# A decoder layer with a streamed weight ring: whole chunks loaded in pairs

### What is the reference?

```python
def reference(x, ctx, mask, w1, w2, b2, sparse_mask, bias, ln_w, w_q, w_k, w_v, w_out, W, b, lora):
    x = x + gelu(layernorm(x) @ ((w1 @ w2.T) * sparse_mask) + b2)      # a 512x512 mix
    h = rmsnorm(layernorm(x)) * ln_w
    q, k, v = h @ w_q.T, ctx @ w_k.T, ctx @ w_v.T                        # 32 heads of 128
    p = softmax(where(mask, q @ k.T + bias, -inf))                       # per head, 128x128
    x = x + (p @ v).reshape(128, 4096) @ w_out.T
    n = layernorm(x)
    return x + n @ W.T + b + lora(n)
```

### What does the change do?

The host lays the first 30 chunks out as 15 pairs, in which each partition has the 8 KB of the first chunk and then the 8 KB of the second in one run. SyncE loads a pair with one transfer of 2 MB into two neighbouring ring slots, with one semaphore for each pair of slots (6 in place of 12). Before it writes a pair of slots again it waits until both have been used, and TensorE waits for the pair's semaphore before it uses either chunk. The last two chunks are still loaded in quarters.

```diff
--- before.py
+++ after.py
@@ -46,18 +46,18 @@
     return order
 
 
-def build(nc, x, keep_mask, w12, sparse_mask, b2, stream, ctx_tail, ctx_all, bias_tail, bias_all, ln_weight,
+def build(nc, x, keep_mask, w12, sparse_mask, b2, pairs, last_pair, ctx_tail, ctx_all, bias_tail, bias_all, ln_weight,
           ffn_weight, ffn_bias, lora_a, lora_b, lora_starts, batch_index, out, lora_rank):
     S, D = x.shape
     DC = D // P
     HEADS = bias_all.shape[1] // P
     CHUNKS = HEADS // 4
-    CHUNK = stream.shape[2]
+    CHUNK = last_pair.shape[2]
     RANKS = lora_a.shape[0]
     N_STARTS = lora_starts.shape[0]
     ORDER = stream_order(CHUNKS)
     assert S == P and D == 512 and CHUNK == 4 * D and RANKS <= P // 2
-    assert stream.shape[0] == len(ORDER) == 4 * CHUNKS
+    assert 2 * pairs.shape[0] + 2 == len(ORDER) == 4 * CHUNKS
 
     fast = Plan(keys=TAIL, heads=4, per_chunk=1, units=CHUNKS, lag=2, prob_slots=3)
     full = Plan(keys=P, heads=1, per_chunk=4, units=HEADS, lag=8, prob_slots=9)
@@ -145,7 +145,7 @@
         x_in, sp_in, keep_in, small_in, lora_in = sem("x_in"), sem("sp_in"), sem("keep_in"), sem("small_in"), sem("lora_in")
         ctx_in, bias_in, ffn_w_in = sem("ctx_in"), sem("bias_in"), sem("ffn_w_in")
         full_ctx_in, full_bias_in = sem("full_ctx_in"), sem("full_bias_in")
-        weights_in = [sem(f"weights_in{i}") for i in range(RING)]
+        weights_in = [sem(f"weights_in{i}") for i in range(RING // 2)]
         last_in = [[sem(f"last_in{w}_{c}") for c in range(DC)] for w in range(2)]
         out_stored = sem("out_stored")
 
@@ -233,17 +233,18 @@
             sp.dma_start(ctx_tail_sb[:].rearrange("p c k -> p (c k)"), ctx_tail).then_inc(ctx_in, 16)
             sp.dma_start(ffn_w[:].rearrange("p c t -> p (c t)"), ffn_weight).then_inc(ffn_w_in, 16)
             for n in range(len(ORDER)):
-                if n >= RING:
-
+                if n < len(ORDER) - 2 and n % 2 == 0:
+                    if n >= RING:
+
+                        sp.wait_ge(chunk_used, n - RING + 2)
+                    pair = weights[:, n % RING:n % RING + 2, :].rearrange("p n w -> p (n w)")
+                    sp.dma_start(pair, pairs[n // 2]).then_inc(weights_in[n % RING // 2], 16)
+                elif n >= len(ORDER) - 2:
                     sp.wait_ge(chunk_used, n - RING + 1)
-                if n < len(ORDER) - 2:
-                    sp.dma_start(weights[:, n % RING, :], stream[n]).then_inc(weights_in[n % RING], 16)
-                else:
-
                     for c in range(DC):
                         quarter = slice(c * D, (c + 1) * D)
                         sp.dma_start(weights[:, n % RING, quarter],
-                                     stream[n][:, quarter]).then_inc(last_in[n - len(ORDER)][c], 16)
+                                     last_pair[n - len(ORDER) + 2][:, quarter]).then_inc(last_in[n - len(ORDER)][c], 16)
                 if n == 0:
                     sp.dma_start(bias_of[fast], bias_tail).then_inc(bias_in, 16)
             for i in range(2):
@@ -628,7 +629,7 @@
 
                 at = place(kind, n)
                 if at < len(ORDER) - 2:
-                    pe.wait_ge(weights_in[at % RING], 16 * (at // RING + 1))
+                    pe.wait_ge(weights_in[at % RING // 2], 16 * (at // RING + 1))
                 else:
                     for c in range(DC):
                         if quarter is None or quarter == c:
@@ -890,6 +891,9 @@
         "lora_a": lora_a.reshape(ranks, D), "lora_b": lora_b.transpose(0, 2, 1).reshape(ranks, D),
         "lora_starts": a(L0_ffn_lora_start_indices),
     }
+    chunks_of = shared.pop("stream")
+    shared["pairs"] = chunks_of[:-2].reshape(-1, 2, P, 4 * D).transpose(0, 2, 1, 3).reshape(-1, P, 8 * D)
+    shared["last_pair"] = chunks_of[-2:]
     shared = {n: np.ascontiguousarray(v) for n, v in shared.items()}
     in_maps = []
     for b in range(CORES):
```

### What does the profiler show before the change?

The page is one execution under the profiler, slowest core; times in us unless marked ns, Lnnn a source line. Parts: engine busy times, 40 slices in busy tenths (PEclk is TensorE's granted clock), DMA queues, the critical chain, the costliest instruction groups (busy, mean ns, idle before and its releaser), DMA issues.

```text
span 134.4 us, 2347 instructions; the slowest of 8 cores (130.7 to 134.4 us)
## 1 busy us (share of the span) xinstructions
PE 99.3 (74%) x976; PEld 58.6 (44%) x976; DVE 41.6 (31%) x118; ACT 27.8 (21%) x69; POOL 14.5 (11%) x32
## 2 busy tenths in 40 slices
PE   0199999999710578759698998849335996869991
PEld 0134444333210442618274948419020753736690
DVE  0040126129095013254353242522200252310252
ACT  0311100141146000131322132311300221223320
POOL 3020010001668600000000000000000000000050
PEclk9999999999975557999999999999995599999999
DMA  3989999999999999999999999999999999993002
GB/s 83 246 249 322 360 338 296 340 314 334 339 341 327 341 329 363 332 319 327 339 349 327 336 344 329 353 322 322 341 336 300 351 349 301 280 278 142 11 0 78
DMA packets 8162, 39.28 MB, mean 292 GB/s; under 512 B 1394, under 2 KB 1778, under 8 KB 4180
## 3 DMA queue, kind: packets, MB, share of 16 engines
q1 hardware_dynamic: 7440, 38.87, 87.9%
q10 hardware_dynamic: 708, 0.22, 0.9%
HBM read 38.82 MB, written 0.26 MB: 291 GB/s over the span
## 4 chain that ended last, share of the span: by engine, by line
DMA 46%; issue 24%; PE 17%; DVE 5%; POOL 3%; ACT 2%; DVEq 0%; SPq 0%; POOLq 0%
DMA weights<-stream 41%; PE bank L679 6%; DMA x_rows<-x 5%; PE bank L714 4%; PE bank L730 2%; PE bank L573 2%; PE bank L775 2%; POOL numbers L266 1%; DVE g_rows L511 1%; ACT g_turned L385 1%; PE bank L651 1%; ACT norm_rows L356 1%; DVE numbers L441 1%; DVE residual L559 0%; DVE k_rows L495 0%
## 5 line engine op out<-in xcount | busy, mean ns | idle before, releaser
L679 PE MATMUL bank<-weights,ctx_tail_sb 128*32 128x128 f32 x512 | 19.4, 293 | 11.2 <-issue 7.4
L679 PEld LDWEIGHTS bank<-weights,ctx_tail_sb 128*32 128x32 f32 x512 | 14.8, 117 | 16.4 <-issue 14.6
L580 PE MATMUL bank<-w_sb 128*128 128x512 f32 x32 | 16.7, 682 | 6.3 <-DMA w_sb<-w 6.3
L714 PE MATMUL bank<-weights,k_turned 128*32 128x512 f32 x64 | 10.4, 712 | 5.3 <-DMA weights<-stream 5.3
L580 PEld LDWEIGHTS bank<-w_sb 128*128 128x128 f32 x32 | 6.9, 221 | 14.6 <-issue 8.3
L730 PE MATMUL bank<-prob_turned,vo_rows 128*128 128x128 f32 x64 | 10.7, 297 | 0.3 <-ACT vo_rows L394 0.3
L714 PE MATMUL bank<-weights,v_turned 128*32 128x128 f32 (+1 forms) x112 | 9.6, 417 | 1.4 <-DMA weights<-stream 1.4
L775 PE MATMUL bank<-g_turned,q_turned 128*128 128x128 f32 x64 | 8.9, 282 | 2.1 <-ACT g_turned L385 2.1
L326 POOL TENSOR_TENSOR x_lo<-x_turned,x_hi 128x256 fp32r<-128x256 f32 x2 | 1.5, 732 | 82.8 <-ACT x_hi L418 82.8
L511 DVE COPY g_rows<-bank 128x512 f32<-128x512 f32 x8 | 5.5, 690 | 13.3 <-PE bank L714 13.3
L730 PEld LDWEIGHTS bank<-prob_turned,vo_rows 128*128 128x128 f32 x64 | 8.8, 202 | 1.8 <-issue 1.2
(11 more groups left out here) (102 smaller groups left out, 104.5 us busy)
## 6 DMA issues: line engine op xcount, KB each, us to landing
weights<-stream SPq DMA_DIRECT2D x30, 1024.0 KB, 26.4
w_sb<-w SPq DMA_DIRECT2D x4, 512.0 KB, 8.7
weights<-stream SPq DMA_DIRECT2D x8, 256.0 KB, 22.0
sp_mask<-sparse_mask SPq DMA_DIRECT2D x1, 1024.0 KB, 14.0
ffn_w<-ffn_weight SPq DMA_DIRECT2D x1, 1024.0 KB, 14.7
bias_tail_sb<-bias_tail SPq DMA_DIRECT2D x1, 512.0 KB, 18.8
x_rows<-x SPq DMA_DIRECT2D x1, 256.0 KB, 6.3
out<-gelu_rows SPq DMA_DIRECT2D x2, 128.0 KB, 1.8
```

Of the source, the lines that this page charges most:

```text
L580: mm = pe.matmul(mix_ps[c][:], w12_sb[:, d, 0, cols(c)], w12_sb[:, d, 1, :], start=d == 0, stop=d == DC - 1)
L679: mm = pe.matmul(dst[group_rows(j), 0:P], ctx_of[:, c, :], w[:, c, j, :], start=c == 0, stop=c == DC - 1)
L714: mm = pe.matmul(dst[group_rows(j), at], rows[:, group_rows(j)], w[:, j, of_axis, :], start=True, stop=True)
```

### What were the times without the change?

| what | value |
|---|---|
| time, median of 3 runs | 137.93 us (136.02 to 138.3) |
| the profiled execution's own time | 136.65 us |
| its span on the slowest core | 134.4 us (cores: 130.7 to 134.4) |
| PE busy | 99.3 us, 74% |
| DVE / ACT / POOL busy | 31% / 21% / 11% |
| DMA moved | 39.28 MB, mean 292 GB/s |
| chain that ended last: DMA weights<-stream | 41% of the span |

### What happened to the run time?

Run time went up by 2.1%.

The kernel with the whole chunks loaded in pairs takes 139.25 us (median of 10 runs, 137.96 to 141.84); the kernel before, run beside it, takes 136.36 us (135.55 to 138.5). The ratio is 1.0213, with a 95% interval of 1.017 to 1.0257: 2.9 us slower, with an interval on both sides of 2%. Some executions of any of these kernels run at a lower clock or over 1.5% above that kernel's fastest; medians in this text are of all runs, and ratios and intervals leave those executions out.

The account below looks back on a forecast made before the run. The prediction took TensorE to be waiting for the weight stream from about 84 us on. It summed 137.9 + 2.9 (o5 held for v7) - 1.5 (larger packets) = 139.3 us, 8 times in 10 between 136.8 and 141.5.

Parts of the forecast that it names:

- o5 waits for v7, and its 2.9 us of work come between that landing and v7's projection: At the last pair of whole chunks, o5's work moves behind the joint landing, on the path setting the end: 2.9 us added.
- The pair of q7 and v6 is delayed too, but its work fits before the last pair lands: At the last pair but one, the later landing was to add no time, its work ending before o5 and v7 land.
- TensorE is busy from v7 to its last matmul: Behind the last whole chunk, TensorE has no idle time, so the 2.9 us delay before v7's projection reaches the end.
- Half the packets save 1.5 us: Over the 30 whole chunks, fewer and larger packets save 1.6 to 2.8 us, nothing if memory bandwidth limits; 1.5 us taken.
- Waiting for two free slots costs nothing: At the twelve-chunk ring, it costs about one chunk of queue depth with eight or so in flight, counted as nothing.

### Why was the prediction right in its direction, half in its size, and wrong in its path?

The last four whole chunks of the stream are called q7, v6, o5 and v7; with the change they are its last two pairs. Behind them come only the last two chunks, o6 and o7, in quarters.

**The cause.** The kernel became 2.9 us slower (136.36 to 139.25 us) because TensorE may use a chunk only when its neighbour has landed too, and at the end of the stream there is no work in hand to cover that. It isn't the transfers: with 1 MB transfers and nothing shared but the signals of two neighbouring slots the kernel lost 2.8% (1.5 to 4.2). And most of it is the last two pairs: with q7, v6, o5 and v7 as single transfers in the changed kernel, the loss was 0.75% (0.3 to 1.2) instead of 2.1% (1.7 to 2.6).

**The total was luck in part.** The forecast was a loss of 1.4 us, from 137.9 to 139.3 us; the loss was 2.9 us, twice that. The time still came out at 139.25 us because two errors of about 1.5 us cancelled: the kernel before took 136.36 us beside the change and not 137.9, and the gain of 1.5 us from larger packets didn't come.

**"o5 waits for v7, and its 2.9 us of work come between that landing and v7's projection": the order is right, the path is not.** The prediction saw the loss in the last pair. On all eight cores of the changed kernel v7's projection does start 2.86 to 2.87 us behind o5, with no idle time for v7's data. But before the change it stood 2.9 to 3.8 us behind, on four cores because v7 had not landed, so this stretch became 0.4 us shorter as a mean. And on seven of eight cores o5 was not held back by the last pair's landing: it started 2.5 us later as a mean (118.4 against 115.9 us) because TensorE came to it late. On the slowest core the pair had landed by 118.4 us and TensorE used o5 at 121.84. The loss measured, 2.9 us, has the size of this term, but nothing in the traces ties it to it. The mechanism is a real one all the same: with q7 and v6 alone as single transfers TensorE stood 2.1 to 4.1 us before o5 on all eight cores, and the kernel lost 3.4% (2.8 to 4.0).

**"The pair of q7 and v6 is delayed too, but its work fits before the last pair lands": wrong, and this is the step that failed.** q7 started 2.0 us later as a mean (111.5 against 109.5 us), after idle stretches of 1.3 to 5.2 us, and its work ended after the last pair had landed: one core of eight waited for that pair, for 0.18 us. q7 to o5 took 6.3 to 8.8 us on the seven cores whose granted clock, from 3 us before q7 to o5, was 0.56 to 0.83, and 5.6 us on the one at 1.00. Before the change three cores were at 0.82 there and five at 1.00. Each of the two pairs alone is enough for the whole loss: with o5 and v7 alone as single transfers the kernel still lost 2.7% (1.8 to 3.6), since TensorE came to o5 late, and with q7 and v6 alone single it lost the 3.4% above.

**"TensorE is busy from v7 to its last matmul": true of the slowest core, not of all.** On the slowest core v7 came 3.56 us later and the last matmul 10.4 us behind it in both traces. Over the eight cores v7 came 2.1 us later, and the spans grew by 1.7 us, as before the change three cores stood idle 0.3 to 1.4 us behind v7 for the last two chunks.

**"Half the packets save 1.5 us": mis-sized, 0.4 us at most can be read.** Over 60 to 110 us the cores drew 333.8 GB/s with 8 KB packets and 335.0 GB/s with 16 KB ones, 0.4% of a 94 us stream. On another chip the kernel with 8 KB packets and shared signals drew 332.9 GB/s, and the three with 16 KB packets in most of the stream drew 327.6 to 329.8, so no gain there either. The sum had taken the lower rate of the stretch with 2 KB runs (277 GB/s at 0.97 busy) for a cost of each packet and carried it on to larger ones. That fails where something behind the packets sets the rate, which the prediction had named and given too little weight; what sets it no run shows. The Trainium skill, HBM Reference, section "Specifications (TRN2)", says that two cores which share a memory domain and both stream get about 358 GB/s each. The 334 to 335 GB/s here lie 7% below that at either packet size, which is near it, though no run here had a core stream alone. Without the gain the forecast would have been 137.9 + 2.9 - 0.4 = 140.4 us from the 137.9 us known then, or 138.9 us from the 136.36 us measured beside the change, against 139.25.

**"Waiting for two free slots costs nothing": not quite.** The prediction took the median of all transfers, 26.4 us from issue to landing, for the depth of the queue throughout. At 55 to 70 us it is less, and pairs thin it out: first core 2 before, then core 2 after, issues of 55 to 60, 60 to 65 and 65 to 70 us (size, median us to landing).

```profile
weights<-stream SPq DMA_DIRECT2D x2, 1024.0 KB, 17.7
weights<-stream SPq DMA_DIRECT2D x3, 1024.0 KB, 19.3
weights<-stream SPq DMA_DIRECT2D x2, 1024.0 KB, 21.0
```

```profile
weights<-pairs SPq DMA_DIRECT2D x1, 2048.0 KB, 12.4
weights<-pairs SPq DMA_DIRECT2D x1, 2048.0 KB, 10.6
weights<-pairs SPq DMA_DIRECT2D x1, 2048.0 KB, 11.7
```

A pair needs 6.2 us of the stream for itself, so at most one other pair stood ahead of it. The windows of core 2, before and after, 63 to 66 us (busy times, PEclk, DMA share, GB/s):

```profile
63.00:66.00 3.00, 2.53 (x38) 1.13 (x27) 1.90 (x6) 0.69 (x4) 0.00 (x0) 1.00 0.99 347
```

```profile
63.00:66.00 3.00, 2.28 (x18) 0.62 (x6) 1.52 (x5) 0.47 (x2) 0.00 (x0) 0.89 0.69 287
```

The DMA engines fell to 0.69 busy there, and on core 3 to 0.70, 0.9 us of DMA time each; on core 6 they fell to 0.86. Core 2 is the slowest core of that execution. In the trace before, no core falls below 0.94 in this part. It isn't needed for the loss: with the signals alone in pairs the engines stayed at 0.92 or more. Nor does it explain the 0.75% that remain when the last four chunks are single: one core fell to 0.77 there, but the slowest one stayed at 0.95 or more. What the double slot waits cost by themselves was not run and stays open.

**The low clock.** Behind an idle stretch of 5.15 us q7's eight matmuls took 1.94 us at a granted clock of 0.50, the 1.2 GHz level, against 1.06 at 1.00, the 2.4 GHz level. The Trainium skill, TensorE: Matmul & The Clock Gate, section "What's actually happening", says that the throttled clock is the default and that activity releases it. The trace agrees: on that core the clock was back at 1.00 when o5 began, after 8.76 us of work with little idle time. The low clock follows from the idle stretch that the shared signal makes, and on the slowest core it is most of the delay: q7 to o5 took 3.2 us more than the 5.56 us of the core at 1.00. With q7 and v6 single it sits behind o5 instead (o5 to v7 in 4.07 us instead of 2.87). Whether the kernel would gain from keeping it up isn't settled. With 1.9 us of matmuls put into the wait before q7 the clock stayed at 1.00 on five of eight cores, six of eight then waited for o5's landing, and the kernel lost 2.4% (1.7 to 3.1) as against 2.2% (1.4 to 3.1) without. No gain shows, but one of about 1 us could hide in these intervals.

### What carries over to other kernels?

The grain of a transfer's signal is a latency: where the consumer keeps up with the stream, doubling it holds the work of the first half back until the second has landed, and makes one long wait out of short ones, behind which the clock can be low. Look at every coarse transfer near the end, and not at the last alone: here one pair made fine won nothing (2.7% and 3.4% lost), both together most of the loss (0.75% left). Before larger packets are counted as a gain, see whether the rate already stands at the same figure with share 1.00 whatever the stretch; and read the queue's depth in the window where it is least, not as a median of the whole.

### What I had not expected of the hardware

- Twice the run length changed nothing in the rate: 8 KB and 16 KB packets, 1 MB and 2 MB transfers, 333.8 and 335.0 GB/s over eight cores at a DMA share of 0.98 to 1.01.
- A single late landing moves the low clock about: idle before q7, the cost is in q7 to o5 (up to 8.76 us against 5.56); idle before o5, it is in o5 to v7 (4.07 us against 2.87). Where another landing stands right behind, keeping the clock up gained nothing that these runs can show (ratio 1.0237 with the filling, 1.0224 without).
- Waiting for two free slots at once thinned out a queue of twelve slots: at 63 to 66 us the DMA engines lost 0.9 us on two of eight cores.
